# The last expert stage of a language tower as a pipeline over batches

### Which function is being tuned?

```
logits = flat @ router_w + router_bias          # 4096 tokens, 16 choices
probs = softmax(logits); top_w, top_i = top_k(probs, 2)
norm_w = top_w / (sum(top_w) + 1e-6)
routed = combine[:, 15:16] * flat               # choice 15 is the token itself
for e in range(15):
    y = silu(flat @ gate_w[e]) * (flat @ up_w[e]) @ down_w[e]
    routed = routed + combine[:, e:e+1] * y
shared = silu(conv1d(hidden, conv_w, 3 taps, causal)) * (hidden @ shared_up_w) @ shared_down_w
return shared + routed
```

### What does the change do?

*Regions in place of packed blocks.* Each of the 15 experts has its own region of 4096 + 128 rows in `ex_slots`; behind them come 78 dummy blocks, and these are what the first stage blanks now. A row's slot is the start of its expert's region plus the count so far (`used`), so it is known once the batch's own tokens are counted.

*A pipeline over batches.* DVE's list is now `norm_stats(i+2)`, `settle(i-1)` (slots), `norm_apply(i+2)`, `hidden(i-1)`, `add_shared(i-2)`, `choose(i)`. PE's is `turn(b)`, convolution of b-1, `count(b-1)`, up of b-1, down of b-2, `router(b)`. The banks of the transposes, of gate and of up are single now. The best two come from `max` and `max_index`, tile by tile. POOL stores a batch's eight tiles of rows (`scatter`) as soon as the slots are there, with the power of a later norm in front; second choices go out from a copy of the rows (`rows1`, two batches), which ACT makes (`copy_rows`) and which has to wait until the stores of the batch before last have landed.

*Table and pads.* After the last batch DVE works out, on one partition, where each block lies (`table`). The 128 rows behind each region's last used row are overwritten with blank rows by 15 DMAs, eight on SP and seven on ACT, at addresses that these engines read from SBUF. Softmax (`soft`) and shares come after that.

*Ten pairs in flight.* RING goes from 6 to 10 and YRING from 4 to 8; a pair is loaded by two DMAs of one block, each at an address that SP reads from the table.

The diff, cut to its core:

```diff
-        RING, YRING = 6, 4
+        RING, YRING = 10, 8
...
+            sp.wait_ge(pads_made, 2)
+            sp.wait_ge(pad_ready, 1)
+            for e in range(0, EX, 2):
+                at = sp.value_load(pad_at[0:1, e:e + 1], min_val=0, max_val=DUMMY - P)
+                sp.dma_start(slots[ds(at, P), :], pads[:, e, :]).then_inc(pad_stored, 16)
+            sp.wait_ge(S.ex_cleared, 16)
+            sp.wait_ge(table_ready, 2)
             sp.wait_ge(gu_done, NB)
+            sp.wait_ge(pad_stored, 16 * EX)
+            sp.wait_ge(sent, 16 * NT)
...
-                sp.dma_start(zs[:, j % RING, :, :], slots[2 * j * P:(2 * j + 2) * P, :].rearrange("(s p) c -> p s c", p=P)).then_inc(zs_loaded[j % RING], 16)
+                for s in range(2):
+                    at = sp.value_load(row_at[0:1, 2 * j + s:2 * j + s + 1], min_val=0, max_val=DUMMY + (BLOCKS - 1) * P)
+                    sp.dma_start(zs[:, j % RING, s, :], slots[ds(at, P), :]).then_inc(zs_loaded[j % RING], 16)
...
+            def scatter(b):
+                pool.wait_ge(slot_ready, b + 1)
+                for n in range(b * TT, (b + 1) * TT):
+                    pool.indirect_dma_start(slots, bass.IndirectOffsetOnAxis(ap=slot[:, 0, n:n + 1], axis=0),
+                                            rows[:, n, :], None).then_inc(sent, 16)
+                if b >= 2:
+                    pool.wait_ge(sent1[b % 2], 16 * TT * (b // 2))
+                pool.iota(rows1[:, b % 2, :, D].bitcast(I32), pattern=[[2 * P, TT]], base=RESULTS + 2 * b * T + 1, channel_multiplier=2).then_inc(marked, 1)
+                pool.wait_ge(marked, b + 1)
+                pool.wait_ge(copied, b + 1)
+                for t in range(TT):
+                    pool.indirect_dma_start(slots, bass.IndirectOffsetOnAxis(ap=slot[:, 1, b * TT + t:b * TT + t + 1], axis=0),
+                                            rows1[:, b % 2, t, :], None).then_inc(sent1[b % 2], 16)
...
+            for i in range(NB + 1):
+                if i + 2 < NB:
+                    rstd_of(i + 2)
+                if i >= 1:
+                    scatter(i - 1)
...
+            def copy_rows(b):
+                act.wait_ge(z_ready, b + 1)
+                if b >= 2:
+                    act.wait_ge(sent1[b % 2], 16 * TT * (b // 2))
+                act.activation(rows1[:, b % 2, :, 0:D], rows[:, b * TT:(b + 1) * TT, 0:D], ACT.Identity).then_inc(copied, 1)
...
+            for b in range(NB):
+                turned(b)
+                copy_rows(b)
+                if b:
+                    silu(b - 1)
...
+            for i in range(NB):
+                if i + 2 < NB:
+                    norm_stats(i + 2)
+                if i >= 1:
+                    settle(i - 1)
+                if i + 2 < NB:
+                    norm_apply(i + 2)
+                if i >= 1:
+                    hidden(i - 1)
+                if i >= 2:
+                    add_shared(i - 2)
+                choose(i)
+            add_shared(NB - 2)
+            settle(NB - 1)
+            table()
+            soft()
+            hidden(NB - 1)
+            shares()
+            add_shared(NB - 1)
+            dve.wait_ge(pad_stored, 16 * EX)
...
+            turn(0)
+            prepare()
+            router(0)
+            for b in range(1, NB):
+                turn(b)
+                shared_gate(b - 1)
+                count(b - 1)
+                shared_up(b - 1)
+                if b >= 2:
+                    shared_down(b - 2)
+                router(b)
+            shared_down(NB - 2)
+            count(NB - 1)
+            shared_gate(NB - 1)
+            shared_up(NB - 1)
+            shared_down(NB - 1)
```

More of the change, by code:

```diff
@@ L2313, in experts_stage @@
         w = sb("w", [P, EX * WROW])
-        rows = sb("rows", [P, NT, ROWLEN])
+        rows, rows1 = sb("rows", [P, NT, ROWLEN]), sb("rows1", [P, 2, TT, ROWLEN])
         zT = sb("zT", [P, DK, NB * TP])
@@ L2317, in experts_stage @@
         var_eps, rstd = sb("var_eps", [P, NT]), sb("rstd", [P, NT])
[L2318 to L2323, removed]
+        gate, hid = sb("gate", [I, T]), sb("hid", [I, 2, T])
@@ L2465, in _ @@
             act.activation(second[:, :], gap[:, :], ACT.Exp, scale=-1.0).then_inc(soft_out, 1)
-            for b in range(NB):
-                silu(b)
             for i in range(PAIRS + 2):
@@ L2524, in norm_apply @@
                 last.then_inc(z_ready, 1)
-            norm_stats(0)
-            for b in range(NB):
-                if b + 1 < NB:
-                    norm_stats(b + 1)
-                norm_apply(b)
-            dve.wait_ge(consts_made, 2)
-            dve.tensor_copy(descend[:, :], iota_i[:, :])
-            dve.tensor_copy(step[:, :], step_i[:, :])
-            dve.tensor_copy(place[:, :], place_i[:, :])
-            dve.tensor_copy(block[:, :], block_i[:, :]).then_inc(consts_cast, 1)
-            dve.wait_ge(consts_cast, 1)
@@ new lines, in soft, with shares @@
+            def soft():
+                dve.tensor_tensor(other[:, :, :], logits[:, :, :], best[:, 0, :].unsqueeze(2).to_broadcast([P, NT, E]), ALU.subtract).then_inc(soft_in, 1)
+                dve.tensor_tensor(gap[:, :], best[:, 0, :], best[:, 1, :], ALU.subtract).then_inc(soft_in, 1)
+            def shares():
+                dve.wait_ge(soft_out, 1)
+                link(dve.tensor_reduce(total[:, :], other[:, :, :], AX_X, ALU.add))
+                link(dve.tensor_scalar(den[:, :], total[:, :], 1e-6, 1.0, ALU.mult, ALU.add))
+                link(dve.tensor_tensor(den[:, :], den[:, :], second[:, :], ALU.add))
+                link(dve.reciprocal(share[:, 0, :], den[:, :]))
+                link(dve.tensor_tensor(share[:, 1, :], share[:, 0, :], second[:, :], ALU.mult))
@@ L2608, in _ @@
[L2608 to L2618 removed]
+            norm_stats(0)
@@ L2673, in router, with count @@
                                        start=(k == 0), stop=(k == DK - 1))
                 mm.then_inc(logits_done, 1)
-            turn(0)
-            pe.wait_ge(prep_copied, 1)
-            for b in range(NB):
-                if b + 1 < NB:
-                    turn(b + 1)
-                router(b)
-            def shared_first(b):
+            def count(b):
+                if b == 0:
+                    pe.wait_ge(consts_made, 2)
+                else:
+                    pe.wait_ge(counts_taken, b)
+                pe.wait_ge(chosen_ready, b + 1)
+                each = bank[7][:, 0:2 * TT * E].rearrange("p (w e t) -> p w e t", w=2, e=E)
+                by_expert = chosen[:, :, :].rearrange("p t e -> p e t")
+                pe.matmul(each[:, 0, :, :], ones[:, :], by_expert, start=True, stop=True)
+                pe.matmul(each[:, 1, :, :], below[:, :], by_expert, start=True, stop=True).then_inc(counted, 1)
@@ L2703, in shared_down @@
                 mm.then_inc(o_done, 1)
[L2705 to L2715 removed]
+            turn(0)
+            prepare()
+            router(0)
[12 more added lines that the diff above has]
+            shared_down(NB - 1)
             pe.wait_ge(w_loaded, 16 * 5)
[L2718 removed]
+            pe.wait_ge(table_ready, 2)
             pe.wait_ge(x_added, NB)
```

288 lines of the change are left out of this document (152 added, 136 removed).

### Where does the old version spend its time?

The page is one execution under the profiler, slowest core; times in us unless marked ns, Lnnn a source line. Parts: engine busy times, 40 slices in busy tenths (PEclk is TensorE's granted clock), DMA queues, the critical chain, the costliest instruction groups (busy, mean ns, idle before and its releaser), DMA issues. The chain is left out here.

```text
span 2597.5 us, 43176 instructions
## 1 busy us (share of the span) xinstructions
PE 2176.9 (84%) x13073; PEld 1688.5 (65%) x13073; DVE 1583.4 (61%) x4481; ACT 1329.7 (51%) x2652; POOL 728.0 (28%) x828
## 2 busy tenths in 40 slices
PE   3899999999999999958895594698889999695982
PEld 2788888888888888835564472455556656563762
DVE  4555665566555655445764794887777879541225
ACT  2344454445444544424554684577778879210330
POOL 5211111111111111132345673122222222236442
PEclk9799999999999999979996797789989989677996
DMA  6630010001000000022222435222222221313346
GB/s 105 174 34 0 9 35 1 0 9 36 1 0 9 3 1 0 1 78 50 38 62 56 127 116 202 87 58 65 75 75 75 76 74 50 102 40 117 116 141 245
DMA packets 209474, 165.38 MB, mean 64 GB/s; under 512 B 108321, under 2 KB 167377, under 8 KB 209297
## 3 DMA queue, kind: packets, MB, share of 16 engines
q1 hardware_dynamic: 190832, 120.71, 17.9%
q0 software_dynamic: 14240, 38.35, 4.9%
q10 hardware_dynamic: 4224, 4.19, 0.5%
HBM read 91.07 MB, written 72.11 MB: 63 GB/s over the span
## 5 line engine op out<-in xcount | busy, mean ns | idle before, releaser
L630 PE MATMUL psum_o<-w_s,hid_s 128*128 128x256 f32 x3072 | 384.0, 284 | 19.1 <-ACT hid L434 19.1
L616 PE MATMUL psum_h<-xn2T_s,w_s 128*128 128x512 f32 x1536 | 391.1, 405 | 6.8 <-ACT hid L434 3.7
L630 PEld LDWEIGHTS psum_o<-w_s,hid_s 128*128 128x128 f32 x3072 | 371.8, 188 | 27.0 <-issue 19.1
L433 ACT ACTIVATE hid_s<-psum_h,b 128x512 fp32r<-128x512 f32 x256 | 176.5, 690 | 391.9 <-PE psum_h L616 376.5
L616 PEld LDWEIGHTS psum_h<-xn2T_s,w_s 128*128 128x128 f32 x1536 | 284.5, 191 | 88.8 <-ACT hid L434 21.8
L2127 DVE CUSTOM_DVE_ANT_0 ra_z<-ra_psum_s,rhat 128x128 f32<-128x128 f32 (+3 forms) x512 | 228.7, 483 | 95.0 <-PE ra_psum_s L2242 81.9
L2077 ACT ACTIVATE ra_z<-ra_z,ra_nm 128x128 f32<-128x128 f32 (+3 forms) x512 | 244.7, 556 | 0.0
L2006 POOL TENSOR_SCALAR_AFFINE_SELECT ra_z<-ra_z 128x512 f32<-128x512 f32 x128 | 81.4, 636 | 449.5 <-DVE ra_z L2164 449.5
L2254 PE MATMUL ra_psum_p<-ident,ra_z 128*128 128x128 f32 x1280 | 183.1, 295 | 1.0 <-ACT turned L2069 1.0
L517 DVE TENSOR_TENSOR hid_s<-hid,hid_s 128x1024 fp32r<-128x1024 f32 x128 | 156.1, 1223 | 43.3 <-ACT hid L434 42.3
L2242 PE MATMUL ra_psum_s<-ra_k_st,ra_q_st 48*128 48x128 f32 (+3 forms) x512 | 127.7, 368 | 62.9 <-DVE ra_mx L2127 39.4
(11 more groups left out here) (379 smaller groups left out, 4183.7 us busy)
## 6 DMA issues: line engine op xcount, KB each, us to landing
ex_slots<-blank SPq DMA_DIRECT2D x1, 10296.0 KB, 33.8
ex_zT<-ex_slots SPq DMA_DIRECT2D x39, 264.0 KB, 3.0
ex_rows<-ex_slots SPq DMA_DIRECT2D x8, 1056.0 KB, 9.3
w<-in_L_tok_w SPq DMA_DIRECT2D x8, 1024.0 KB, 7.8
ra_scratch<-ra_hi SPq DMA_DIRECT2D x32, 256.0 KB
ra_scratch<-ra_lo SPq DMA_DIRECT2D x32, 256.0 KB
ra_q_st<-ra_scratch SPq DMA_DIRECT2D x128, 64.0 KB, 1.8
ra_k_st<-ra_scratch SPq DMA_DIRECT2D x128, 64.0 KB, 1.9
```

The source lines that it names most:

```text
L433: act.activation(hid_s[:, 0, m, :], psum_h[:, m % 2, :], ACT.Gelu, bias=b1[:, m:m + 1])
L616: mm = pe.matmul(psum_h[:, m % 2, :], w1_s[:, w_part, k, m * P:(m + 1) * P], xn2T_s[:, x_part, k, :], start=(n == 0 and k == 0), stop=(n = ...
L630: mm = pe.matmul(psum_o[:, t // 2, (t % 2) * D:(t % 2 + 1) * D], hid_s[:, h_part, m, t * P:(t + 1) * P], w2_s[:, w_part, m, :], start=(n = ...
```

### What were the times without the change?

| | us |
|---|---|
| median of 3 runs (lowest, highest) | 2596.42 (2593.27, 2599.57) |
| profiled execution | 2599.22 |
| its span, first to last instruction | 2597.5 |
| PE busy | 2176.9 (84%) |
| DVE busy | 1583.4 (61%) |
| ACT busy | 1329.7 (51%) |
| POOL busy | 728.0 (28%) |

### What happened to the run time?

Faster: a run takes 2.5% less time than it did.

The changed kernel takes 2532.88 us (median; 2530.03 to 2537.59), the kernel before on the same chip 2597.99: a ratio of 0.9751 with a 95% interval of 0.9735 to 0.9768. The forecast had 2551 and ended at 2538 on its fast side. The gain is 65 us where 46 were expected, so the question is where the other 19 came from. The profiled execution of the changed kernel took 2534.65 us, its span 2532.9, against 2597.5 before.

The account below looks back on a forecast made before the run. Bounds were taken to be POOL's 64 indirect stores after all routing, then a loop with too few load buffers. First load -33.4 and loop -12.4 gave -45.8: profiled 2599.2 to 2553.4, median 2551; range 2538 to 2573.

Parts of the forecast that it names:

- the 13.4 us for a batch: Pipeline on PE: 11.7 us of work at full clock plus 1.7 for a falling clock, in every batch.
- the loop's 15.7 us: Block loop: with ten buffers the wait for loads goes, a pair falls from 3.66 to 3.25 us, over 38 steps.
- PE decides, by 8 us over POOL: Pipeline: PE's path lands the last stores at 2363.5, later than POOL's 2355.3, so PE sets the first load.
- POOL's own end: Pipeline: POOL alone, issuing eight batches of stores and four powers, would end at 2352.9, landed 2355.3.
- Rival 3: Pipeline: the clock holds and POOL bounds at 2355, -54 us, 2542; chance 0.12, including better.
- DVE under the other paths, the powers in front: Pipeline: DVE needs 9.8 us a batch, under 11.7; with powers before stores, norms never wait for eight issues.
- The wait on ACT: Pipeline: copying rows waits for landed stores, silu behind it; a 13.5 us loop, one batch in about 12.3, below 13.4.
- Table and pads: Behind the last slots: table steps 8.7 us, pad stores 10.3 and 2 landing, covered by POOL's last issues and landing, 13.1.
- Start of the loop: First load to PE's first dense matmul: address reading, second half and second pair later, smaller loads sooner; +3.3 us.
- Tail: Last stores and return of the results behind the loop: left alone by the change, unchanged at 46 us.
- Rivals 1, 2, 4 and 6: Dearer clock or issues, 2559 to 2572, 0.19; no loop gain, 2566, 0.10; PE at half clock, 2615, 0.04; no pipelining, 2584, 0.02.
- rival 5: Pipeline: DVE's steps hold up POOL's issues, all 64 at 1.53 us, 2558 to 2560; chance 0.04.

### Why was the forecast right and wrong?

Two terms of the sum were mis-sized: the 13.4 us for a batch, by 9 us in all, and the loop's 15.7 us, worked out over 38 steps that were 36, by 7. These are 16 of the 19 us.

*PE decides, by 8 us over POOL: half right.* PE's batch at full clock was sized at 11.7 us and is 11.43; that holds. POOL's own end was put at 2355.3, last store landed, and that end is what came, 2352.2, with a start 2.2 us earlier. What failed is the step "I take 1.7, nearer to the second: 13.4 us for each batch", the price of a falling clock put on every batch. From the end of the second router (2260.3) to that of the last (2331.6) there are 71.3 us where 80.4 were forecast: one batch of 11.7, one of 13.86 and four of 11.43. This is 9 of the 10.5 us by which the first load came before 2363.5. The rest is a start 2.3 us earlier, less 0.9 us more behind the last router. Rival 3, which had this mechanism and a chance of 0.12, gave 2542; it kept the mis-sized loop. The doubling of the router shows that the dip was no fancy: with the light work doubled it came in three batches of five. In the changed kernel it came once in the pipeline, behind a pause of 0.47 us (7.11); a pause of the same length in the kernel with the fill moved (5.42) and two pauses before the changed kernel's last batch (5.33) did not bring it. What decides it stays open. By the rule of the Trainium skill cited in the forecast ("TensorE: Matmul & The Clock Gate", Part 4, transposes don't count as busy) the transposes would add to what is idle; the light stretch with its eight transposes did not bring the clock down here, and the runs don't tell transposes from router matmuls.

*DVE under the other paths, the powers in front: right*, and worth more than the forecast said, since it priced only the order as it stands. Moved behind, the powers cost 61.8 us in front of the first load, more than the 41.8 that the pipeline had gained.

*The wait on ACT, "covered by PE's path": right in its mechanism, 2.9 us short.* The loop through it was put at 13.5 us, and its bound of 12.3 us for a batch was too high, since batches ran at 11.4. Part of that loop, the silu behind the copy, was what PE paused for in batch 2, where POOL lost 1.0 us by it, and showed later as POOL's waits for slots.

*Table and pads: right.* Pads on SP took 9.26 us for eight, on ACT 9.45 for seven; the first load waited for the last rows (landed 2352.2, first load 2353.0).

*The loop: mechanism right, size off by 7 us.* "The results' copies span 139.2 us for 38 steps, 3.66 each": the chain's mark at 2550.52 is the 37th copy, so these are 36 steps, and the last ones are short. The 35 full steps took 136.4 us (2411.33 to 2547.71), 3.90 each, and 35 x (3.90 - 3.25) = 22.6. "The same number from the other side" was a coincidence that kept me from counting. PE's idle time inside the loop, 15.5 us, is too little, since a matmul's end is modelled in this profile; the weight loads show more of the wait. The kernel before, 2360 to 2560, and then the kernel before with eight buffers:

```profile
PEld ex_bank L2733 <- DMA ex_zT<-ex_slots: 51.9, 29, 26.1
...
PE ex_bank L2733 <- DMA ex_zT<-ex_slots: 40.7, 20, 25.4
```
```profile
PEld ex_bank L2733 <- DMA ex_zT<-ex_slots: 25.9, 1, 25.9
```

51.9 - 26.1 = 25.8 us in 28 waits inside the loop, for 22.6 lost, and none with eight buffers.

*Start of the loop, +3.3.* +1.1 in one trace of the changed kernel and +3.5 in the other (17.9 us from first load to first copy, at a granted clock of 0.64 for 0.69): inside the bounds. *Tail: +0.9 for 0.* Rivals 1, 2, 4 and 6 did not come; of rival 5 there is one trace, an issue of 1.91 us beside the table's steps in one place, where the others took 0.95 to 1.10.

The terms in all: -8.4 in front of the first load, -2.2 at the start of the loop, -6.9 in it, -2.2 in the earlier stages, +0.9 behind: -18.8, which is the distance from -45.8 to -64.6.

### What carries over to other kernels?

Count the steps between two marks of a chain before dividing by them, and leave the short ones at the end out; an agreement of two numbers is no check if neither has been counted. A ring of buffers should be sized by round trip over step, and checked again when a change adds an instruction to the round trip. In a pipeline over four queues, look at the order inside each queue first: one small operation behind eight issues cost more than the whole pipeline had gained, and where two engines are level, only relief for both shows.

### What did the runs show that I had not expected?

- PE kept its full clock through 2.6 us of router matmuls and transposes in each of four batches of 11.43 us, and lost it in three of five batches when the router's matmuls were doubled. A pause of 0.47 us behind the light part went with gate matmuls of 7.11 us in one kernel and of 5.42 in another.
- A fill of 3.61 us on POOL held up four overlapping casts of DVE until it ended, 2.5 to 2.6 us each for 0.17 to 0.19; moved, it held up another small DVE instruction (1.82 us for 0.17). DVE's statistics and its copies out of PSUM beside it were not held up.
- With six buffers, the round trip of the changed kernel's ring was 2.3 us longer than before; 1.0 us of it is in the two loads with an address read each, in place of one without.
- The same code in front of a stage put its first norm anywhere between 2229 and 2236 us from kernel to kernel, as much as the smaller effects here; the distance from the first norm to the first load repeats to 0.2 us (119.1 and 118.9 in two traces).
